# A decoder kernel on eight cores: two DMA queues at the start, an identity built on GpSimd, early memsets, the step bias first in its PSUM bank, and a new stream order

## The chip, the cores and the metric

The kernel runs on the 8 cores of one Trainium2 chip, each on 4 of 32 batch entries and without talking to the others. The metric is the device time in microseconds of the slowest core. Runs before the change took 184.06, 183.8 and 182.42 us, median 183.8.

## The reference

Two decoder layers on x of shape (32, 64, 128), float32, each with a mixer, a cross attention and a mixture of experts, every part with a layer norm in front and a residual behind. Cut to the parts that the change touches, the first mixer is

```
combined = norm(x) @ in_proj_w;  u, x_gate = split(combined)
u = silu(conv3(u) + conv_b)
delta, b, c = split(u @ x_proj_w)
delta = softplus(delta @ dt_proj_w + dt_proj_b);  a = -exp(A_log)
h_t = exp(delta_t * a) * h_(t-1) + delta_t * b_t * u_t          # 16 states, scanned over 64 tokens
y_t = sum over states of h_t * c_t;  y = (y + u * D) * silu(x_gate);  out = y @ out_proj_w
```

After it come: cross attention with 16 heads of 64 on the context with a padding mask, 8 experts of width 256 with the best two taken; then in layer 1 self attention with rotary positions, cross attention, and 8 experts of width 512 with the best two.

## The kernel before

Each core has 256 tokens in two streams of 128 (t = 0 and 1, two batch entries each). Tokens lie on partitions for norms and softmax, features for projections. PSUM is used by bank: stream 0 has banks 0 to 3, stream 1 banks 4 to 7, named `at(t, i)`.

Every engine has its program written out by hand, with semaphores between them. SP issues all weights as a few packed tensors in the order of use (`load`, L401, and x at L403); ACT issues the bias row `b_dt` and the mask (L837, L838). The front end is common to both streams: statistics of x on VectorE (L924 to L926), a power on GpSimd (L863), the normalised x (L931), its transposes through an identity that comes with the pack `lead` (L439), `in_proj`, `fuse_steps` (the product of two step weights), `turn_ctx` (transposed context), a convolution on VectorE (L1150, L1151), and `steps_of`: the step sizes in bank 3 for stream 0, one bias matmul for each half, and B and C, which `steps_of` on VectorE splits into three bfloat16 parts (L957 to L961). ACT makes the softplus of the steps as Abs, Exp, Ln (L763 to L767). Then VectorE writes delta (L964) and du (L965).

The scan takes two states at a time, 8 steps for a stream. For each, TensorE spreads B and C rows over the partitions (`spread`), ACT makes decays (L755), VectorE multiplies (L940) and scans (L948), GpSimd weighs with C (L882), and TensorE adds through the identity (`add_states`). Before, B rows are in `at(t, 0)` and y in `at(t, 3)`.

After the front end each engine calls `run`, which goes through the steps of `program(t)` of the two streams in turns: `TURNS` says for each engine how many steps of one stream come before the other's next. `WARM` gives the matmuls on zeros put ahead of some steps to keep TensorE busy.

## Time and profile before

| | us |
|---|---|
| Median of 3 runs (lowest, highest) | 183.8 (182.42, 184.06) |
| Profiled execution, its own time | 183.57 |
| Its span on the slowest core, core 3 | 181.8 |
| Spans of the eight cores | 179.0, 179.6, 179.7, 181.8, 178.6, 180.0, 181.5, 178.9 |
| Mean granted clock of the eight | 0.99, 0.99, 0.991, 0.953, 0.99, 0.991, 0.962, 0.99 |
| Busy on core 3: TensorE, VectorE, ACT, GpSimd | 159.1, 120.8, 71.8, 37.4 |

The span runs from the first to the last instruction of a core. The time of the execution is longer by what lies around it. The granted clock is a share of TensorE's full speed. A busy share is an average over stages that are bound by different engines, so it is read by stage. All weights, 12 MB, are loaded in the first 41 us.

### The profile page before, as it was taken

To read this page: it belongs to the slowest core of one execution; us is meant where nothing else is said; L and a number is where in the kernel's file an instruction comes from. 1 tells how busy PE (TensorE), PEld (TensorE's weight loads), DVE (VectorE), ACT (ScalarE), POOL (GpSimd) and SP (SyncE) were. 2 spreads that over 40 slices of the span, in tenths; PEclk is the share of its full clock that TensorE was granted. 3 is DMA by queue.
4 is the path that set the end of the run, shared out by engine and by line. 5 is a ranking of instruction groups with operands and counts; after the bars stand their busy time and mean duration, and the time that the engine had idled before them with its cause. 6 is when DMAs were issued, how large, how long until landed. Compare 5 with 4: busy or idle time off the path is not lost.

```text
span 181.8 us, 3639 instructions; the slowest of 8 cores (178.6 to 181.8 us)
## 1 busy us (share of the span) xinstructions
PE 159.1 (88%) x1415; PEld 124.8 (69%) x1415; DVE 120.8 (66%) x323; ACT 71.8 (40%) x184; POOL 37.4 (21%) x50
## 2 busy tenths in 40 slices
PE   7698789985899859898999997898788899999994
PEld 2377556673688537577999985445446498998994
DVE  2445799699999653652979999865263592676552
ACT  2165896337868114624223220115322173371120
POOL 1500165251576424061200020200202100100000
PEclk9879975999579999999999999999999999999999
...
DMA packets 2195, 12.47 MB, mean 69 GB/s; under 512 B 377, under 2 KB 1026, under 8 KB 1666
## 3 DMA queue, kind: packets, MB, share of 16 engines
...
q8 instruction: 11, 0.18, 0.4%
...
q14 instruction: 6, 0.05, 0.1%
HBM read 12.11 MB, written 0.13 MB: 67 GB/s over the span
## 4 chain that ended last, share of the span: by engine, by line
PE 42%; issue 20%; DVE 11%; POOL 3%; ACT 2%; DVEq 0%; POOLq 0%
PE ps L425 40%; DVE swept L948 2%; POOL rstd L863 2%; DVE ps L940 2%; DVE xn L931 1%; PE ps L439 1%; POOL x_res L871 1%; POOL swept L882 1%; DVE scores L1015 1%; DVE row_max L1012 1%; ACT scores L791 1%; ACT probsT L795 1%; DVE stats L924 1%; ACT early L799 1%; PE ps L591 0%
## 5 line engine op out<-in xcount | busy, mean ns | idle before, releaser
L425 PE MATMUL ps<-xT,pack_moe 128*128 128x128 f32 x256 | 33.1, 277 | 0.0
L425 PEld LDWEIGHTS ps<-xT,pack_moe 128*128 128x128 f32 x256 | 30.6, 192 | 0.6 <-issue 0.5
L882 POOL TENSOR_TENSOR swept<-swept,c_copy 128x512 f32<-128x512 f32 x16 | 20.3, 1269 | 32.3 <-DVE swept L948 31.6
L425 PE MATMUL ps<-pack_moe,swept 128*128 128x128 f32 x192 | 26.2, 279 | 0.7 <-DVE x_res L1128 0.6
L425 PE MATMUL ps<-warm 128*128 128x512 bf16 x83 | 24.0, 407 | 1.2 <-DVE warm L1136 1.2
L425 PEld LDWEIGHTS ps<-pack_moe,swept 128*128 128x128 f32 x192 | 23.3, 192 | 1.6 <-issue 1.2
L755 ACT ACTIVATE decay<-late,pack_mamba 128x128 f32<-128x128 f32 x64 | 19.8, 391 | 3.7 <-DVE late L966 3.7
L425 PE MATMUL ps<-swept,pack_lead 128*128 128x256 f32 x64 | 19.8, 456 | 1.4 <-POOL swept L882 1.4
L948 DVE TENSOR_TENSOR_SCAN swept<-decay,ps 128x512 f32<-128x512 f32 x16 | 19.5, 1221 | 2.0 <-ACT decay L755 0.8
L863 POOL TENSOR_TENSOR rstd<-var_eps,half 128x1 f32<-128x1 f32 x12 | 6.6, 549 | 67.2 <-DVE var_eps L926 67.2
L425 PEld LDWEIGHTS ps<-swept,pack_lead 128*128 128x128 f32 x64 | 13.6, 225 | 6.5 <-POOL swept L882 3.6
L1128 DVE SCALAR_TENSOR_TENSOR x_res<-ps,gate,x_res 128x128 f32<-128x128 f32 x32 | 10.9, 348 | 8.3 <-PE ps L425 7.7
L737 ACT COPY xT<-ps 128x128 f32<-128x128 f32 x12 | 3.2, 265 | 29.5 <-PE ps L439 29.5
L425 PEld LDWEIGHTS ps<-warm 128*128 128x128 bf16 x83 | 8.3, 108 | 8.0 <-issue 3.1
L827 ACT ACTIVATE swept<-ps,pack_moe 128x128 f32<-128x128 f32 x32 | 9.0, 382 | 11.1 <-PE ps L425 11.1
L940 DVE TENSOR_TENSOR ps<-late,ps 128x512 f32<-128x512 f32 x16 | 11.1, 692 | 2.2 <-PE ps L425 1.8
L822 ACT ACTIVATE gated<-ps 128x256 f32<-128x256 f32 x16 | 6.0, 382 | 14.8 <-PE ps L425 14.8
L795 ACT COPY probsT<-ps 128x1024 f32<-128x1024 f32 x6 | 6.1, 1010 | 11.5 <-PE ps L591 11.5
L425 PEld LDWEIGHTS ps<-bc_split,sel 96*128 96x128 bf16 x64 | 5.1, 116 | 6.1 <-DVE ps L940 4.7
L439 PE MATMUL ps<-pack_lead,xn 128*128 128x128 f32 x12 | 3.9, 325 | 6.1 <-DVE xn L931 6.0
L425 PE MATMUL ps<-bc_split,sel 96*128 96x128 bf16 x64 | 6.2, 254 | 3.4 <-DVE ps L940 3.4
L1110 DVE TENSOR_SCALAR swept<-ps,pack_moe 128x128 f32<-128x128 f32 x32 | 8.9, 341 | 0.0
...
## 6 DMA issues: line engine op xcount, KB each, us to landing
...
pack_mamba<-in_mamba SPq DMA_DIRECT2D x1, 673.0 KB, 7.8
...
```

The source lines that it names most:

```text
L425: return pe.matmul(out_ap, lhsT, rhs, start=start, stop=stop)
L439: pe.transpose(at(t, norm_bank(l), P), xn[:, t, :], ident).then_inc(xnT_done[t], 1)
L755: ins = act.activation(decay[:, s % RING, i, c, :], delta[:, c, cols(t)], ACT.Exp, scale=a_neg[:, c, n:n + 1])
L795: act.copy(probsT[:, t].rearrange("p h q -> p (h q)"), banks(t, probs_bank(k))).then_inc(pT_ready[t], 1)
L822: act.activation(gated[:, t, e % RING, :], at(t, e % RING, C0 * P), ACT.Tanh, scale=0.5).then_inc(tanh_done[t], 1)
L827: ins = act.activation(hidden[:, t, e % RING, c, :], at(t, bank_slot(m, e) % RING)[:, c * P:(c + 1) * P], ACT.Relu, bias=b_1[:, e, c:c + 1])
L863: pool.tensor_tensor(rstd[:, t:t + 1], var_eps[:, t:t + 1], half[:, t:t + 1], ALU.pow).then_inc(rstd_ready[t], 1)
L882: pool.tensor_tensor(weighed[:, s % RING], state[:, s % RING], c_rows, ALU.mult).then_inc(hc_done[t], 1)
L940: dve.tensor_tensor(at(t, 2).rearrange("p (i c t) -> p i c t", i=PAIR, c=NC), du[:, :, cols(t)].unsqueeze(1).to_broadcast([P, PAIR, NC, P] ...
L948: dve.tensor_tensor_scan(state[:, s % RING].rearrange("p i c t -> p (i c t)"), decay[:, s % RING].rearrange("p i c t -> p (i c t)"), at(t, 2),
L1110: ins = dve.tensor_scalar(hidden[:, t, e % RING, c, :], at(t, bank_slot(m, e) % RING)[:, c * P:(c + 1) * P], b_1[:, e, c:c + 1], 0.0, ALU. ...
L1128: dve.scalar_tensor_tensor(x_res[:, t, :], at(t, 3, D), gate[:, t, e:e + 1], x_res[:, t, :], ALU.mult, ALU.add).then_inc(acc_done[t], 1)
```

## The change

- `lead` is gone. The convolution weights go with `w_in`; `mamba` is cut into `steps` (the two step weights) and the rest. ACT issues `w_in`, the smaller `mamba`, `b_dt` and the mask; SP issues x, `steps`, context and the others.
- The identity is a tile of its own, made on GpSimd by a memset of ones and a select. The V memsets come before the power instead of after it.
- On TensorE the step bias of stream 0 is put into bank 0 right after `in_proj` (`step_bias`), with a wait for the small loads, ahead of the fused weight. `step_inputs` (B and C) then come before `step_rates`. The context is transposed after that, and its copy on ACT comes after the softplus.
- On VectorE `y_sum` and `a_neg` come after the split of B and C.
- B rows are now in `at(t, 3)`, and y in `at(t, 0)`; stream 1's first spread also waits for its delta.
- `TURNS` has other numbers for all four engines.

TensorE's order in the front end, from the first warm matmuls to the scan, before (`early` holds the bias row, and as weight the fused one; `pack_lead` the identity; `bc_split` the split B and C):

```order
L425 MATMUL ps<-warm 128x512 x3
L425 MATMUL ps<-xT,pack_w_in 128x256 x4
L425 MATMUL ps<-pack_mamba 128x256 x4
L455 MATMUL ps<-pack_lead,ctx_in 128x128 x2
L425 MATMUL ps<-early 128x128
L425 MATMUL ps<-u_act,early 128x128 x2
L425 MATMUL ps<-early 128x128
L425 MATMUL ps<-u_act,early 128x128 x2
L425 MATMUL ps<-u_act,pack_mamba 96x128 x2
L425 MATMUL ps<-ctxT,pack_keys 128x256 x4
L425 MATMUL ps<-bc_split,sel 128x128 x8
```

The same place now:

```order
L424 MATMUL ps<-warm 128x512 x3
L424 MATMUL ps<-xT,pack_w_in 128x256 x4
L424 MATMUL ps<-early 128x128 x2
L424 MATMUL ps<-pack_steps 128x256 x4
L424 MATMUL ps<-u_act,pack_mamba 96x128 x2
L424 MATMUL ps<-u_act,early 128x128 x4
L454 MATMUL ps<-ident,ctx_in 128x128 x2
L424 MATMUL ps<-bc_split,sel 128x128 x8
L424 MATMUL ps<-ctxT,pack_keys 128x256 x6
```

The two bias matmuls went from among the step matmuls to before the fused weight, B and C to before the rates, the context and the first keys to behind them.

GpSimd's order at the start, before (`ISA` is an instruction that the compiler sets ahead of the next one):

```order
L897 MEMSET half 128x2
L898 MEMSET early 1x128
L863 ISA
L863 TENSOR_TENSOR rstd<-var_eps,half 128x1 x2
L903 MEMSET V_0 128x576
L903 MEMSET V_1 128x576
L906 MEMSET V_0 64x32
```

The same place now:

```order
L911 MEMSET half 128x2
L912 MEMSET early 1x128
L913 MEMSET ident 128x128
L915 ISA
L915 AFFINE_SELECT ident<-ident 128x128
L917 MEMSET V_0 128x576
L917 MEMSET V_1 128x576
L920 MEMSET V_0 64x32
L920 MEMSET V_1 64x32
L920 MEMSET V_0 64x32
L920 MEMSET V_1 64x32
L877 TENSOR_TENSOR rstd<-var_eps,half 128x1 x2
```

The power of both streams now stands behind the identity and all V memsets.

TensorE's order in the late attention part before (`scores` are the probabilities to transpose, `pack_attn,xT` and `pack_attnx,xT` output projections, `V_1,probsT` the values, L439 the transposes after a norm):

```order
L658 MATMUL ps<-pack_lead,xn 128x128
L425 MATMUL ps<-warm 128x512 x5
L425 MATMUL ps<-pack_attn,xT 128x128
L591 MATMUL ps<-pack_lead,scores 128x128 x8
L425 MATMUL ps<-warm 128x512 x2
L439 MATMUL ps<-pack_lead,xn 128x128
L425 MATMUL ps<-V_1,probsT 64x18 x16
L425 MATMUL ps<-warm 128x512 x2
L425 MATMUL ps<-xT,pack_attnx 128x128
L658 MATMUL ps<-pack_lead,xn 128x128
```

The same place now (those transposes at L438):

```order
L667 MATMUL ps<-ident,xn 128x128
L600 MATMUL ps<-ident,scores 128x128 x8
L424 MATMUL ps<-warm 128x512 x5
L424 MATMUL ps<-pack_attn,xT 128x128
L424 MATMUL ps<-V_1,probsT 64x18 x16
L424 MATMUL ps<-warm 128x512 x2
L438 MATMUL ps<-ident,xn 128x128
L667 MATMUL ps<-ident,xn 128x128
L424 MATMUL ps<-warm 128x512 x2
L424 MATMUL ps<-pack_attnx,xT 128x128
L424 MATMUL ps<-warm 128x512 x2
```

One stream's output projection and next norm moved behind the other stream's transposes.

The diff, cut:

```diff
 
 
 PACKS = {
-    "lead": (("ident", P), ("w_conv", NC * 3), ("b_conv", NC)),
-    "w_in": (("w_in", 2 * DI),),
-    "mamba": (("w_xd", NC * DI), ("w_dt", NC * DI), ("w_xbc", NC * 3 * 2 * N), ("a_log", NC * N), ("d_par", NC), ("k_scan", K_SCAN)),
+    "w_in": (("w_in", 2 * DI), ("w_conv", NC * 3), ("b_conv", NC)),
+    "steps": (("w_xd", NC * DI), ("w_dt", NC * DI)),
+    "mamba": (("w_xbc", NC * 3 * 2 * N), ("a_log", NC * N), ("d_par", NC), ("k_scan", K_SCAN)),
     "shape": (("k_shape", K_SHAPE), ("w_out", NC * D)),
     "keys0": (("w_kv0", 2 * HP * P),),
     "attnx": (("w_qkvx", 3 * D), ("b_qkx", 2), ("bvx", D), ("w_px", D), ("box", D)),
...
     "tensor": (
-        1, 2, 1, 3, 4, 1, 1, 1, 1, 1, 1, 1, 4, 1, 1, 3, 1, 1, 1, 3, 1, 8, 5, 1, 1, 1, 3, 3,
...
+        2, 3, 2, 1, 2, 1, 3, 4, 4, 1, 1, 3, 1, 1, 1, 3, 1, 8, 5, 1, 1, 1, 3, 3, 4, 1, 2, 3,
...
                 sp.dma_start(packs[group][:], a[group]).then_inc(loaded[group], 16)
 
             sp.dma_start(x_in[:], a["x"]).then_inc(x_loaded, 16)
-            load("lead")
-            load("w_in")
-            load("mamba")
+            load("steps")
             sp.dma_start(ctx_in[:], a["ctx"]).then_inc(ctx_loaded, 16)
             load("keys0")
             load("shape")
...
                 ins.then_inc(inproj_done, 1)
 
             def fuse_steps():
-                pe.wait_ge(loaded["mamba"], 16)
+                pe.wait_ge(loaded["steps"], 16)
                 for m in range(NC):
                     for c in range(NC):
                         ins = mm(ps[:, 7, m * DI:(m + 1) * DI], w_xd[:, c, m * P:(m + 1) * P], w_dt[:, c, :], c == 0, c == NC - 1)
                 ins.then_inc(inproj_done, 1)
 
-            def steps_of(t):
-
-                if t == 0:
-                    pe.wait_ge(ones_set, ROW)
-                    pe.wait_ge(small_loaded, 32)
-                    pe.wait_ge(wstep_ready, 1)
-                    pe.wait_ge(u_ready, NC)
-                z = ps[:, (3, 7)[t], 0:NC * P]
+            def step_bias(t):
                 for m in range(NC):
-                    mm(z[:, m * P:(m + 1) * P], b_dt[:, m * P:(m + 1) * P], ones_row, True, False)
+                    mm(ps[:, (0, 7)[t], m * P:(m + 1) * P], b_dt[:, m * P:(m + 1) * P], ones_row, m == 0, False)
+
+            def step_rates(t):
+                for m in range(NC):
                     for c in range(NC):
-                        ins = mm(z[:, m * P:(m + 1) * P], w_step[:, c, m * P:(m + 1) * P], u_act[:, c, cols(t)], False, c == NC - 1)
-                if t == 0:
-                    ins.then_inc(z_done[t], 1)
+                        ins = mm(ps[:, (0, 7)[t], m * P:(m + 1) * P], w_step[:, c, m * P:(m + 1) * P], u_act[:, c, cols(t)], False,
+                                 m == NC - 1 and c == NC - 1)
+                return ins
+
+            def step_inputs(t):
                 bc = ps[0:96, 2, 0:P] if t == 0 else ps[0:96, 7, 2 * P:3 * P]
                 for c in range(NC):
                     ins = mm(bc, w_xbc[:, c, :], u_act[:, c, cols(t)], c == 0, c == NC - 1)
-                if t == 1:
-                    ins.then_inc(z_done[t], 1)
+                return ins
+
+            def steps_of(t):
+
+                if t == 0:
+                    pe.wait_ge(loaded["mamba"], 16)
+                    pe.wait_ge(u_ready, NC)
+                    step_inputs(t).then_inc(bc_done[t], 1)
+                    pe.wait_ge(wstep_ready, 1)
+                    step_rates(t).then_inc(z_done[t], 1)
+                    turn_ctx()
                 else:
-                    ins.then_inc(bc_done[t], 1)
+                    step_bias(t)
+                    step_rates(t)
+                    step_inputs(t).then_inc(z_done[t], 1)
 
 
             def keys0(_, u):
...
                 if g == 0:
                     pe.wait_ge(split_ready[t], 1)
                 if g == 0 and t == 1:
+                    pe.wait_ge(delta_ready[t], 1)
 
                     pe.wait_ge(v0_ready, 2 * NP)
                 if g >= 1:
                     pe.wait_ge(bu_done[t], 2 * g)
                 for i in range(2 * PAIR):
                     n = 2 * PAIR * g + i
-                    ins = mm(at(t, 0)[:, i * P:(i + 1) * P], sel[:, n:n + 1].to_broadcast([96, P]), bc_split[:, cols(t)])
+                    ins = mm(at(t, 3)[:, i * P:(i + 1) * P], sel[:, n:n + 1].to_broadcast([96, P]), bc_split[:, cols(t)])
                 ins.then_inc(b_spread[t], 1)
                 if g >= 1:
                     pe.wait_ge(c_copied[t], g)
...
 
                 pe.wait_ge(hc_done[t], s + 1)
                 for i in range(PAIR):
-                    ins = mm(at(t, 3, NC * P), ident, weighed[:, s % RING, i].rearrange("p c t -> p (c t)"), s == 0 and i == 0,
+                    ins = mm(at(t, 0, NC * P), ident, weighed[:, s % RING, i].rearrange("p c t -> p (c t)"), s == 0 and i == 0,
                              s == STEPS - 1 and i == PAIR - 1)
                 ins.then_inc(y_added[t], 1)
 
...
 
             pe.wait_ge(warm_ready, 1)
             fill(bank(2), WARM_START)
-            pe.wait_ge(loaded["lead"], 16)
+            pe.wait_ge(ones_set, IDENT)
             for t in range(STREAMS):
                 norm(t, 0)
             fill(bank(2), WARM_NORM)
             in_proj()
+            pe.wait_ge(ones_set, ROW)
+            pe.wait_ge(small_loaded, 32)
+            step_bias(0)
             fuse_steps()
-            turn_ctx()
             fill(bank(5), WARM_CONV)
             run("tensor", {"keep_warm": keep_warm, "steps": steps_of, "spread": spread, "add": add_states, "keys0": keys0, "values_c": values_of_context, "context": context, "gate_y": gate_y, "norm": norm, "queries0": queries0,
                  "scores0": scores0, "probs": probs, "values0": values0, "out0": out0, "project1": project1, "queries_x": queries_x,
...
             def steps_of(t):
                 act.wait_ge(z_done[t], 1)
                 e = dt_e[:, :, cols(t)]
-                act.activation(e, ps[:, (3, 7)[t], 0:NC * P].rearrange("p (c t) -> p c t", c=NC), ACT.Abs).then_inc(soft_step[t], 1)
+                act.activation(e, ps[:, (0, 7)[t], 0:NC * P].rearrange("p (c t) -> p c t", c=NC), ACT.Abs).then_inc(soft_step[t], 1)
                 act.wait_ge(soft_step[t], 1)
                 act.activation(e, e, ACT.Exp, scale=-1.0).then_inc(soft_step[t], 1)
                 act.wait_ge(soft_step[t], 2)
                 act.activation(e, e, ACT.Ln, bias=1.0).then_inc(soft_step[t], 1)
+                if t == 0:
+                    act.wait_ge(inproj_done, 5)
+                    act.copy(ctxT[:], ps[:, 4, 0:T]).then_inc(ctxT_ready, 1)
 
             def context(t, k):
                 if k == 0:
...
 
 
             act.preload_act_table_set("silu_and_others")
+            act.dma_start(packs["w_in"][:], a["w_in"]).then_inc(loaded["w_in"], 16)
+            act.dma_start(packs["mamba"][:], a["mamba"]).then_inc(loaded["mamba"], 16)
             act.dma_start(b_dt, a["b_dt"]).then_inc(small_loaded, 16)
             act.dma_start(mask_in[:], a["mask"].partition_broadcast(P)).then_inc(small_loaded, 16)
             for t in range(STREAMS):
                 norm(t, 0)
-            act.wait_ge(loaded["lead"], 16)
+            act.wait_ge(loaded["w_in"], 16)
             for c in range(NC):
                 act.wait_ge(inproj_done, c + 1)
                 act.activation(u_conv[:, c, :], ps[:, 2 + c, 0:T], ACT.Identity, bias=b_conv[:, c:c + 1],
...
                 act.wait_ge(conv_done, c + 1)
                 act.activation(u_act[:, c, :], u_conv[:, c, :], ACT.Silu).then_inc(u_ready, 1)
             act.preload_act_table_set("natural_log_exp_and_others")
-            act.wait_ge(inproj_done, 5)
-            act.copy(ctxT[:], ps[:, 4, 0:T]).then_inc(ctxT_ready, 1)
             act.wait_ge(loaded["mamba"], 16)
             act.activation(a_exp[:], a_neg, ACT.Exp).then_inc(a_exp_ready, 1)
             run("scalar", {"steps": steps_of, "context": context, "decay": decays, "keys0": copy_keys0, "copy_c": copy_c, "norm": norm, "queries0": queries0, "shift0": lambda t: exps(t, 0), "max1": exps, "probs": probs,
...
 
             pool.memset(half[:], -0.5).then_inc(ones_set, 1)
             pool.memset(ones_row, 1.0).then_inc(ones_set, 1)
-            pool.wait_ge(ones_set, HALF)
-            for t in range(STREAMS):
-                stats_root(t, 0)
+            pool.memset(ident, 1.0).then_inc(ones_set, 1)
+            pool.wait_ge(ones_set, 3)
+            pool.affine_select(ident, ident, [[1, P]], ALU.is_equal, 0.0, base=0, channel_multiplier=-1).then_inc(ones_set, 1)
             for k in range(2):
                 pool.memset(V1[k][:], 0.0).then_inc(ones_set, 1)
             for i, (k, e) in enumerate((k, e) for e in range(2) for k in range(2)):
-                pool.wait_ge(ones_set, 4 + i)
+                pool.wait_ge(ones_set, 6 + i)
                 pool.memset(V1[k][e * S:(e + 1) * S, :, :, e, HD:], 1.0).then_inc(ones_set, 1)
             pool.wait_ge(ones_set, ONES)
+            for t in range(STREAMS):
+                stats_root(t, 0)
             run("gpsimd", {"context": context, "stats": stats_root, "norm": norm, "weigh": weigh, "sum0": sum0})
 
         @block.vector
...
                 dve.tensor_copy(bc_split[32:64, c], bc_res[32:64, c])
                 link(dve.tensor_copy(bc_mid[64:96, c], bc_res[64:96, c]))
                 dve.tensor_tensor(bc_split[64:96, c], bc_res[64:96, c], bc_mid[64:96, c], ALU.subtract).then_inc(split_ready[t], 1)
-                z = ps[:, (3, 7)[t], 0:NC * P].rearrange("p (c t) -> p c t", c=NC)
+                if t == 0:
+                    for k in range(NC):
+                        dve.tensor_scalar(y_sum[:, k, :], u_act[:, k, :], d_par[:, k:k + 1], None, ALU.mult)
+                    dve.wait_ge(a_exp_ready, 1)
+                    dve.tensor_scalar(a_neg, a_exp[:], -1.0, None, ALU.mult).then_inc(setup, 1)
+                z = ps[:, (0, 7)[t], 0:NC * P].rearrange("p (c t) -> p c t", c=NC)
                 dve.wait_ge(soft_step[t], 3)
                 link(dve.scalar_tensor_tensor(delta[:, :, c], z, 0.0, dt_e[:, :, c], ALU.max, ALU.add))
                 link(dve.tensor_tensor(du[:, :, c], delta[:, :, c], u_act[:, :, c], ALU.mult))
```

## Rows read from the trace of the kernel before

**Rows 1.** View of all cores: span of the core, mean granted TensorE clock.
```profile
core 0: 179.0 us, clock 0.990
...
core 3: 181.8 us, clock 0.953
```

**Rows 2.** TensorE by window, core 3: stretch, length, busy (count), granted clock, DMA share, GB/s.
```profile
5.00:10.00 5.00, 3.36 (x10) 0.79 0.91 287
...
20.00:30.00 10.00, 8.06 (x33) 0.75 1.01 344
```

**Rows 3.** The same view of core 0.
```profile
20.00:30.00 10.00, 7.75 (x39) 1.00 0.99 338
```

**Rows 4.** Timeline of core 3, first part: start us, us, engine, line, operation, [idle before <-releaser].
```profile
0.78 0.19 POOL L898 MEMSET early<- 1x128 f32 x1
...
1.20 3.70 PE L425 MATMUL ps<-warm 128*128 128x512 bf16 x9 [1.20 <-DVE warm L1136]
...
3.39 0.29 DVE L924 BATCH_NORM_STATS2 stats<-x_in 128x6 f32<-128x128 f32 x1 [2.25 <-DMA x_in<-in_x]
...
4.24 1.09 POOL L863 TENSOR_TENSOR rstd<-var_eps,half 128x1 f32<-128x1 f32 x2 [3.27 <-DVE var_eps L926]
...
4.83 0.35 DVE L931 TENSOR_SCALAR xn<-x_in,mean_var,rstd 128x128 f32<-128x128 f32 x1
5.28 1.09 POOL L903 MEMSET V<- 128x576 f32 x2
...
5.36 1.09 DVE L931 TENSOR_SCALAR xn<-x_in,mean_var,rstd 128x128 f32<-128x128 f32 x1 [0.18 <-POOL rstd L863]
...
6.43 0.80 POOL L906 MEMSET V<- 64x32 f32 x4
...
7.07 0.30 DVE L1145 TENSOR_SCALAR bias<-mask_in 128x256 bf16<-128x256 uint8 x1 [0.55 <-DMA mask_in<-in_mask]
...
7.92 3.64 PE L425 MATMUL ps<-xT,pack_w_in 128*128 128x256 f32 x8 [0.44 <-DMA pack_w_in<-in_w_in]
```

**Rows 5.** Timeline of core 3, from the fused weight to the first scan.
```profile
11.39 1.89 PE L425 MATMUL ps<-pack_mamba 128*128 128x256 f32 x8
...
13.32 0.69 DVE L1153 COPY early<-ps 128x512 f32<-128x512 f32 x1 [1.50 <-PE ps L425]
...
14.27 0.45 PE L425 MATMUL ps<-early 1*128 1x128 f32 x2 [0.77 <-DVE early L1153]
...
14.44 0.61 DVE L1161 TENSOR_SCALAR y_sum<-u_act,pack_mamba 128x256 f32<-128x256 f32 x2
...
16.46 0.38 ACT L763 ACTIVATE early<-ps 128x256 f32<-128x256 f32 x1 [1.85 <-PE ps L425]
...
16.89 0.29 DVE L957 CAST bc_split<-ps 96x128 bf16<-96x128 f32 x1 [1.75 <-PE ps L425]
...
17.32 0.42 ACT L767 ACTIVATE early<-early 128x256 f32<-128x256 f32 x1
...
18.33 0.42 DVE L964 SCALAR_TENSOR_TENSOR late<-ps,early 128x256 f32<-128x256 f32 x1
...
20.76 1.22 DVE L948 TENSOR_TENSOR_SCAN swept<-decay,ps 128x512 f32<-128x512 f32 x1 [0.81 <-ACT decay L755]
```

**Rows 6.** Timeline of core 0, the same two places.
```profile
7.61 1.99 PE L425 MATMUL ps<-xT,pack_w_in 128*128 128x256 f32 x8 [0.18 <-DMA pack_w_in<-in_w_in]
...
19.58 1.22 DVE L948 TENSOR_TENSOR_SCAN swept<-decay,ps 128x512 f32<-128x512 f32 x1 [0.81 <-ACT decay L755]
```

**Rows 7.** View of DMA issues, core 3: size, us from issue to landing.
```profile
pack_mamba<-in_mamba SPq DMA_DIRECT2D x1, 673.0 KB, 7.8
...
pack_w_in<-in_w_in SPq DMA_DIRECT2D x1, 256.0 KB, 6.2
```

**Rows 8.** Timeline of core 3, inside the first scan.
```profile
34.69 0.69 DVE L940 TENSOR_TENSOR ps<-late,ps 128x512 f32<-128x512 f32 x1 [1.65 <-PE ps L425]
```

**Rows 9.** Timeline of core 3, late attention part.
```profile
135.53 1.24 PE L425 MATMUL ps<-warm 128*128 128x512 bf16 x5
```

25 lines of the change are left out of this document (11 added, 14 removed), and 10 rows, old and new, of the table TURNS.

## The prediction, made before the changed kernel was run

> **What bounds the kernel now.** I read the view of all cores first, because the time is that of the slowest. Core 3 takes 181.8 us at a mean clock of 0.953, core 0 takes 179.0 at 0.990 [rows 1]. The granted clock by window says where they part: on core 3 it is 0.79 between 5 and 10 us and 0.75 between 20 and 30, on core 0 it is 1.00 in the second stretch [rows 2, 3]. So core 3 was at 1.2 instead of 2.4 GHz for a part of each.
>
> The timelines then give the serial part before anything can be scanned. Each step waits for one before it: x lands, statistics, a power on GpSimd, a normalisation, a transpose, the input projection at 7.92 us, the fused weight at 11.39, its copy at 13.32, the step matmuls at 14.27, Abs at 16.46, delta at 18.33, the first scan at 20.76 [rows 4, 5]. On core 0 projection and first scan start at 7.61 and 19.58 [rows 6]. From the first scan to the end of the span it is 179.0 - 19.58 = 159.4 us on core 0 and 181.8 - 20.76 = 161.0 on core 3; the difference, 1.6, is the second slow stretch: in the scan VectorE waits 1.65 us for a TensorE spread there [rows 8]. From the first scan on no work is removed by this change, so the change is worth what the first scan gains, if the reordering neither gives nor takes. The profiled execution took 183.57 us, 1.8 more than its span; the median of the runs is 183.8, so a sum against it stands 0.2 too low at most.
>
> **The change, on core 3.** *Power and normalisation.* On GpSimd an identity memset, a select and the six V memsets now stand before the power. Ones are done at 0.97 us; the V memsets cost 1.09 + 0.80 [rows 4]; for the select on 128x128 I take 0.5, like one V memset, and 0.2 for the identity memset, a quarter of the elements: 0.97 + 0.2 + 0.5 + 1.09 + 0.80 = 3.6. The variance releases the power at 4.24 [rows 4], so this is hidden, with 0.6 to spare. The unknown is the select with the instruction that the compiler sets ahead of it. Before, the same instruction stood ahead of the power, within the 3.27 us that GpSimd idled [rows 4]: its price is between 0 and 3.27; I take near 0, since the power began right behind its variance. The second normalisation took 1.09 us beside the V memsets, the first 0.35 without them [rows 4]; that gives 0.74 back. Normalised at 4.83 + 0.35 and 5.36 + 0.35 = 5.7, two transposes of some 0.3, three warm matmuls of 0.81/3: the projection can start at 6.9, if its weight is there.
>
> *Its weight.* It was third on SP and landed 6.2 us after issue, the 673 KB pack behind it 7.8 after issue [rows 7]. It is now first on the ACT queue, issued at about 0.8. Bounds: as quick as x, which was first on its queue and let DVE start at 3.39 (issued at 0.75) [rows 4], or 6.2 us again, 7.0. I take 5.3, twice x for twice the bytes plus the sharing; either end costs at most 0.1. So 6.9 against 7.92, 1.0 sooner. The 512 KB for the fused weight is needed at 9.3: with the 7.8 us of the larger pack it lands at 9.0.
>
> *Clock.* TensorE then has work from 1.20 us on with no gap like the ones of 1 us that preceded the first low stretch. At full clock the projection takes 1.99 instead of 3.64 us [rows 6, 4]. Two bias matmuls (0.45 [rows 5]) follow, then the fused weight at 6.9 + 2.0 + 0.45 = 9.3 (11.39 before), 1.9 us long, copy at 11.2 (13.32 before).
>
> *Steps.* Before, copy end to Abs was 16.46 - 14.01 = 2.45 us with two bias groups of 0.45 in it. Both are gone from there (one bank is opened by the bias, early), so 1.55: copy ends at 11.9, Abs at 13.45. The softplus ends three ACT operations later (16.46 to 17.74, 1.28 [rows 5]), 14.75. On DVE: copy until 11.9, three small operations 0.5 (copy to y_sum at 14.44), then the B and C split, which now has its matmuls ahead of the rates, 1.4 (16.89 to delta at 18.33 [rows 5]) to 13.8, y_sum 0.61 and a_neg some 0.2 to 14.6. These two used to run while DVE waited for TensorE (at 14.44) and end just before the softplus, so they cost 0. Delta at 14.8 against 18.33. Delta to first scan stays 2.43: **17.2 instead of 20.76, 3.55 us sooner** on core 3; core 0 by the same steps 17.0 against 19.58, 2.5. Core 3's gain in parts: 1.0 for the start of the projection, 1.65 for its clock, 0.45 lost and 0.9 won by the bias, and 0.5 because delta waits for the softplus and no longer for the split.
>
> *A wait that is added.* Step bias needs the 32 KB mask's semaphore, stands before the fused weight, and the mask is now fourth on ACT, issued about 0.9 us later behind 420 KB. Before, it was issued at 1.3 and DVE could use it at 7.07, 5.7 us later [rows 4]. DVE needs it before the convolution (8.4), TensorE at 8.9. Bounds: 2.2 + 5.7 = 7.9, and 14: 2.2 + 5.7 + 6.2, if it is served only after the projection's weight. I take 8.5 and cost 0, since all the bytes ahead of it on both queues (1.2 MB) are what core 3 had moved by about 8.5 at its 287 GB/s after 5 us [rows 2].
>
> *B rows move to another bank*, so stream 1's first spread waits for delta and not only for the split, two operations of 0.42 later [rows 5]. DVE has the two operations of gate_y to do before it wants the spread: 0. *Scan order.* In scan 0 DVE takes 0.69 + 1.22 us for a step [rows 8, 5] and is the bound, with spreads now ahead of the value projections: 0. Between 0 and the 1.65 of the wait at low clock [rows 8], which I leave in the sum. *Late order.* In the attention part one stream's output projection now comes behind the other's probability transposes (1.04 long) and five warm matmuls (1.24 [rows 9]); between its price of 1.04 + 1.24 = 2.3 lost and the same gained on the other stream; I take 0, as the two streams fill each other's gaps there. *Context copy* on ACT ends before delta: 0.
>
> **Sum.** 183.57 - 3.55 = 180.0, with the slow stretch in the scan kept. The unrounded gains of the sides agree: core 0 would end 2.5 sooner, at 176.5, and is not the slowest. Predicted: **180.0 us**, chance 0.48.
>
> **Rivals.** *A, no slow stretch at all:* then every core is 17.2 to 17.8 + 159.4 = 177 and the time 178.9. For it: fewer gaps in front; against: in scan 0 TensorE gets sparser, as keys come earlier and projections of V later, and on core 3 it was while TensorE had gaps in that scan that the clock fell. Chance 0.15.
>
> *B, the queues share one supply.* The trace shows 287 GB/s between 5 and 10 us with one queue doing nearly all of it [rows 2]. If weights land no sooner, the projection stays at 7.9, the gap and the low clock with it: 0.5 to 1 us is left of the gain, from the bias: 183.0. Chance 0.12. The Trainium skill, "DMA: Bandwidth & Descriptors", section "Issuing engines are not separate DMA queues", says that DMAs started by different engines run on the same 16 DMA engines and interleave, so that a second issuer saves issue time alone. By that rule the sum would be this rival's. Against it stands that the weight also moves ahead of others in order, which needs no bandwidth.
>
> *C, the mask is late (the slower side).* TensorE and DVE both stand at the mask. From the mask the rest is bias 0.45, fused weight 1.9 and all that follows to the scan, 17.2 - 8.9 = 8.3 us. It costs 1 us for each 1 us after 8.9, and breaks even on core 3 at 20.8 - 8.3 = 12.5. At the upper bound, 14: scan at 22.3, span 22.3 + 161.0 = 183.3, time 185.1. Half of the way, at 12, it is 183.1. For it: the last on its queue; against: it is small. Chance 0.13, most of it slower.
>
> *D, GpSimd is late.* With 3.27 for the compiler's instruction the power starts at 6.9, projection 9.6, scan 19.9, time 182.7. Chance 0.07.
>
> *E, the late order costs its 2.3:* 182.3. Chance 0.05.
>
> **Range and chances.** A measurement of this kernel tells about 1%, 1.84 us, from no change: faster means under 181.96. Faster: forecast, A, and 0.06 of C and D: 0.69. Same: B, E and a little of D: 0.18. Slower: 0.13. The range leaves out the worse half of C and the best of A: 178.3 to 183.1.
>
> **What would show it.** The second normalisation at 0.35 us; the projection at 6.5 to 7.0; no clock below 1.00 before 15 us on any core; Abs at 13 to 14; the first scan at 17.0 to 17.8 on the undisturbed cores, and 159.4 us from there to the end. The forecast is wrong if TensorE idles between projection and bias (C), if the power starts after 5 us (D), if DVE waits for spreads in scan 0 on most cores, or if the distance from first scan to end moves by more than 1 us.

## The result, and the profile after

| | before | changed |
|---|---|---|
| median, us (lowest, highest), 4 runs each | 183.34 (182.42, 184.06) | 187.88 (187.58, 189.24) |
| profiled execution, us | 183.57 | 187.58 |
| its span on the slowest core | 181.8 (core 3) | 185.9 (core 5) |

The ratio is 1.0265 with an interval of 1.0191 to 1.0339: 2.7% slower, where 2.1% faster was forecast. In some executions the cores of one or both dies run at a mean clock of 0.80 to 0.88 and take 11 to 17 us longer; every span and event below is of cores above 0.93 (six of the eight in the profiles of e6, e7 and e16), and every time and ratio of executions without slowed cores.

All cores (span, mean granted clock) of the changed kernel. Seven are slow, core 6 is not:

```profile
core 0: 185.1 us, clock 0.963
...
core 5: 185.9 us, clock 0.963
core 6: 180.3 us, clock 0.991
```

The timeline of core 5 (start, length, engine, line, operation, [idle before <- what ended it]). PE is TensorE, DVE VectorE, ACT ScalarE and POOL GpSimd; SPq and ACTq are the instructions with which SyncE and ScalarE issue transfers:

```profile
1.24 0.29 POOL L915 TENSOR_SCALAR_AFFINE_SELECT ident<-ident 128x128 f32<-128x128 f32 x1
...
2.17 0.44 SPq L402 DMA_DIRECT2D pack_keys<-in_keys  x1
2.36 0.35 ACTq L854 DMA_DIRECT2D mask_in<-in_mask  x1
...
4.69 0.29 DVE L940 BATCH_NORM_STATS2 stats<-x_in 128x6 f32<-128x128 f32 x1 [3.50 <-DMA x_in<-in_x]
...
5.54 1.08 POOL L877 TENSOR_TENSOR rstd<-var_eps,half 128x1 f32<-128x1 f32 x2 [2.15 <-DVE var_eps L942]
...
6.66 0.35 DVE L947 TENSOR_SCALAR xn<-x_in,mean_var,rstd 128x128 f32<-128x128 f32 x1 [0.17 <-POOL rstd L877]
...
8.61 2.51 PE L424 MATMUL ps<-xT,pack_w_in 128*128 128x256 f32 x8
...
13.44 0.29 DVE L1166 TENSOR_SCALAR bias<-mask_in 128x256 bf16<-128x256 uint8 x1 [6.30 <-DMA mask_in<-in_mask]
...
13.55 1.19 PE L424 MATMUL ps<-early 1*128 1x128 f32 x4 [2.43 <-DMA mask_in<-in_mask]
...
14.66 3.78 PE L424 MATMUL ps<-pack_steps 128*128 128x256 f32 x8
...
18.48 0.69 DVE L1174 COPY early<-ps 128x512 f32<-128x512 f32 x1 [2.82 <-PE ps L424]
...
20.82 0.39 ACT L774 ACTIVATE early<-ps 128x256 f32<-128x256 f32 x1 [3.17 <-PE ps L424]
...
24.57 1.22 DVE L964 TENSOR_TENSOR_SCAN swept<-decay,ps 128x512 f32<-128x512 f32 x1 [0.81 <-ACT decay L766]
```

Up to the second normalisation only x is late: 4.69 instead of 3.39 [rows 4]. Then VectorE stands for 6.30 us and TensorE for 2.43, both at the mask, issued at 2.36 as the fourth transfer of ScalarE and usable 11 us later. Behind it the step bias takes 1.19 for 0.45 in [rows 5] (of a group half the size) and the fusion 3.78 for 1.89. The first scan comes at 24.57 instead of 20.76. The chain of waits (start, length, what) says it in two rows:

```profile
2.36 11.05 DMA mask_in<-in_mask
13.55 7.25 PE ps L424 x24
```

On core 6 the mask lands 1.6 sooner, after a wait of only 0.81 us of TensorE, and the bias and fusion behind it are short, as the timeline of core 6 shows:

```profile
11.80 0.29 DVE L1166 TENSOR_SCALAR bias<-mask_in 128x256 bf16<-128x256 uint8 x1 [4.64 <-DMA mask_in<-in_mask]
11.92 0.68 PE L424 MATMUL ps<-early 1*128 1x128 f32 x4 [0.81 <-DMA mask_in<-in_mask]
...
12.53 1.99 PE L424 MATMUL ps<-pack_steps 128*128 128x256 f32 x8
...
20.24 1.22 DVE L964 TENSOR_TENSOR_SCAN swept<-decay,ps 128x512 f32<-128x512 f32 x1 [0.81 <-ACT decay L766]
```

TensorE by window (stretch, length, busy, granted clock, DMA share, GB/s), first core 5, then core 6: one falls to 1.2 GHz behind its wait, the other stays at 2.4.

```profile
14.00:16.00 2.00, 2.00 (x7) 0.50 0.95 317
```

```profile
12.00:14.00 2.00, 2.00 (x11) 1.00 1.00 155
```

The DMA issues of core 5 (size, us to landing) are to be set beside [rows 7]. The two weights that the front waits for come sooner than before; x took 2.6 us on core 3 before and 2.0 to 2.6 on all its cores, now 2.8 to 3.9:

```profile
pack_keys<-in_keys SPq DMA_DIRECT2D x1, 1024.0 KB, 10.5
...
pack_steps<-in_steps SPq DMA_DIRECT2D x1, 512.0 KB, 7.0
...
pack_w_in<-in_w_in ACTq DMA_DIRECT2D x1, 260.0 KB, 4.0
pack_mamba<-in_mamba ACTq DMA_DIRECT2D x1, 161.0 KB, 7.2
x_in<-in_x SPq DMA_DIRECT2D x1, 128.0 KB, 3.9
```

In the medians over the eight cores, the first scan came at 20.20 before and comes at 24.05 now, 3.85 later. The stretch from there to the end went from 159.4 to 160.6, another 1.2.

### The profile page after: what moved, and what is told of

Same layout as the page of the kernel before. It is cut to its first block, busy times and chain, and to the rows that moved or that the text cites. A ratio compares the mean times of both kernels' runs of the same rounds, so it can differ in the third digit from the quotient of the medians.

```text
span 185.9 us, 3642 instructions; the slowest of 8 cores (180.3 to 185.9 us)
## 1 busy us (share of the span) xinstructions
PE 159.7 (86%) x1415; PEld 124.6 (67%) x1415; DVE 120.4 (65%) x323; ACT 72.4 (39%) x184; POOL 37.8 (20%) x52
## 4 chain that ended last, share of the span: by engine, by line
PE 49%; issue 20%; DVE 13%; DMA 6%; ACT 6%; POOL 4%; ACTq 1%; DVEq 0%; POOLq 0%
PE ps L424 47%; DMA mask_in<-in_mask 6%; DVE swept L964 5%; DVE ps L956 3%; POOL swept L896 2%; POOL rstd L877 2%; ACT decay L766 1%; DVE xn L947 1%; PE ps L438 1%; POOL x_res L885 1%; DVE row_max L1033 1%; DVE scores L1036 1%; ACT scores L805 1%; ACT probsT L809 1%; ACT early L813 0%
## 5 line engine op out<-in xcount | busy, mean ns | idle before, releaser
L424 PE MATMUL ps<-warm 128*128 128x512 bf16 x83 | 25.1, 422 | 1.2 <-DVE warm L1157 1.2
L964 DVE TENSOR_TENSOR_SCAN swept<-decay,ps 128x512 f32<-128x512 f32 x16 | 19.5, 1220 | 2.0 <-ACT decay L766 0.8
L424 PE MATMUL ps<-swept,ident 128*128 128x256 f32 x64 | 17.2, 407 | 1.6 <-POOL swept L896 1.6
L424 PEld LDWEIGHTS ps<-swept,ident 128*128 128x128 f32 x64 | 11.9, 198 | 5.2 <-POOL swept L896 3.4
L956 DVE TENSOR_TENSOR ps<-late,ps 128x512 f32<-128x512 f32 x16 | 11.1, 692 | 2.4 <-PE ps L424 1.7
L805 ACT ACTIVATE scores<-scores 128x1024 f32<-128x1024 f32 x6 | 6.3, 1055 | 9.9 <-DVE scores L1073 6.2
L424 PE MATMUL ps<-bc_split,sel 96*128 96x128 bf16 x64 | 5.4, 232 | 5.2 <-DVE ps L956 4.6
L424 PEld LDWEIGHTS ps<-bc_split,sel 96*128 96x128 bf16 x64 | 4.2, 104 | 7.6 <-DVE ps L956 6.0
```

The source lines that it names most:

```text
L424: return pe.matmul(out_ap, lhsT, rhs, start=start, stop=stop)
L805: act.activation(scores[:, t, :], scores[:, t, :], ACT.Exp).then_inc(exp_done[t], 1)
L956: dve.tensor_tensor(at(t, 2).rearrange("p (i c t) -> p i c t", i=PAIR, c=NC), du[:, :, cols(t)].unsqueeze(1).to_broadcast([P, PAIR, NC, P] ...
L964: dve.tensor_tensor_scan(state[:, s % RING].rearrange("p i c t -> p (i c t)"), decay[:, s % RING].rearrange("p i c t -> p (i c t)"), at(t, 2),
```

## The experiments

The table collects all of them. Times of events are medians over the cores of the profiled execution. "Core span" is the median span of a core over all executions (28 to 122 spans for each kernel). The trials were made on several chips, and the kernel before, run beside them, differs by 0.4 between them, so a difference of spans across trials is good to about that. Within one trial it parts kernels better than the time of the slowest core.

| kernel | x used | projection | mask used | fusion | first scan | core span | ratio to before [interval] |
|---|---|---|---|---|---|---|---|
| before (spans beside the four trials) | 3.17 | 7.94 | 6.72 | 10.83 | 20.20 | 179.6 to 180.0 | 1 |
| changed, first profile | 4.20 | 7.50 | 13.23 | 14.46 | 24.05 | 185.0 | 1.0265 [1.0191, 1.0339] |
| changed, again (e12) | 4.31 | 8.00 | 13.14 | 14.20 | 23.80 | 185.1 | 1.0243 [1.0162, 1.0323] |
| mask and b_dt first on ScalarE (e1) | 3.46 | 9.57 | 7.77 | 13.91 | 23.18 | 183.3 | one run, 186.88 us |
| waits for the mask later (e2) | 4.04 | 7.41 | 13.40 | 9.18 | 19.05 | 180.1 | two runs, 184.39 and 185.52 us, no ratio |
| weights on SyncE (e3) | 3.09 | 6.81 | 7.31 | 9.52 | 17.23 | 178.2 | 0.9743 [0.9665, 0.9821] |
| the same again (e13) | 3.33 | 6.94 | 7.00 | 9.41 | 17.13 | 178.05 | 0.9842 [0.9779, 0.9905] |
| changed, old order tables (e4) | 4.63 | 8.13 | 13.86 | 15.08 | 26.37 | 186.0 | 1.0184 [1.0092, 1.0275] |
| e3 with old order tables (e14) | 3.49 | 6.99 | 7.00 | 9.52 | 19.83 | 179.95 | 0.9979 [0.9928, 1.003] |
| e3 with the bias late (e15) | 3.29 | 7.01 | 11.81 | 9.19 | 17.27 | 178.1 | 0.9831 [0.974, 0.9923] |
| before, w_in on ScalarE (e5) | 4.14 | 8.44 | 8.93 | 11.34 | 20.81 | 180.4 | 1.0091 [0.9919, 1.0262] |
| before, identity on GpSimd (e6) | 3.21 | 7.67 | 6.65 | 10.15 | 19.63 | 179.95 | one run, 183.53 us |
| w_in on SyncE, mask ahead of mamba (e7) | 3.17 | 6.55 | 7.19 | 9.48 | 17.20 | 178.0 | 0.9887 [0.9718, 1.0055] |
| mask and b_dt on SyncE (e16) | 4.28 | 7.47 | 6.74 | 9.96 | 17.68 | 178.75 | one run, 181.54 us |
| changed, TensorE kept busy (e17) | 4.06 | 7.69 | 12.97 | 14.07 | 22.20 | 182.95 | 1.0207 [1.0086, 1.0329] |

The theory is that the mask's place in ScalarE's queue is the loss, and that a low clock behind the wait adds to it. Its rivals are the load on two queues at once (x late, weights slow) and the new order tables.

**Mask first on its queue (e1).**

```diff
-            act.dma_start(packs["w_in"][:], ...); act.dma_start(packs["mamba"][:], ...)
             act.dma_start(b_dt, ...); act.dma_start(mask_in[:], ...)
+            act.dma_start(packs["w_in"][:], ...); act.dma_start(packs["mamba"][:], ...)
```

> The changed kernel, but ACT issues the bias row and the mask first and then w_in and the small mamba pack. Mask theory: the whole loss is that 33 KB landing after 11 us, with TensorE and VectorE standing at it. Then the wait at the step bias is gone, the bias follows the projection, and the time falls by 4 us or more from 187.9, to about 182.5 (181 to 184). Rival, the queues: x and w_in share the DMA engines, x still lands about 1.3 us late, and that and the low clock behind it carry the loss: 185.5 or more. Rival, the order table: no more than 1 us is won: 186.9 or more.

The mask is used at 7.77, but the time expected from that, 182.5, is missed: the one run took 186.88, and the core span fell by only 1.8. So the mask's wait is not the whole loss as long as the rest of the queue stays as it is. The wait has moved to the projection, as the timeline of core 1 shows:

```profile
9.63 3.78 PE L424 MATMUL ps<-xT,pack_w_in 128*128 128x256 f32 x8 [2.50 <-DMA pack_w_in<-in_w_in]
```

w_in, issued at 1.74 instead of 0.82, landed 7.8 us after its issue instead of 4.0. TensorE again idles over 2 us and again runs at half clock behind it (3.78 for eight matmuls). In neither of the two orders tried did this queue bring both in time.

**The waits put later (e2).** Bias and mask's use go behind the fusion.

```diff
-            pe.wait_ge(small_loaded, 32); step_bias(0)      # ahead of fuse_steps()
+            pe.wait_ge(small_loaded, 32); step_bias(0)      # ahead of step_rates(0)
```

> The changed kernel with all DMA issues as they are, but nobody stands at the mask early: the step bias comes right before the rates, behind the fused weight and B and C, and VectorE turns the mask into the bias after the copy of the fused weight. Mask theory: the mask still lands at 11.5 to 13.5 us, but the fused weight starts behind the projection near 11 and the convolution near 10; first scan at 19.5 to 21 us, time 183 to 184.5. Queue rival: the time stays above 186 since x, w_in and the clock are as before.

The fusion comes at 9.18 instead of 14.46 with the mask as late as ever (13.40), and the fusion's clock does not fall (1.89 us long on core 1). The bias, at 13.45, now holds only the step rates; about 5 of the 7 us by which the first scan is later than with one queue (e3, below) are back. That separates wait from landing. A core on which the mask was used only at 15.21 had its first scan at 22.30, so it still decides. The two runs took 184.39 and 185.52 us, one inside and one above the 183 to 184.5 expected; the first scan is sooner than the 19.5 to 21 expected.

**Weights on SyncE behind x (e3, and again as e13).**

```diff
+            load("w_in")
             load("steps")
+            load("mamba")
...
-            act.dma_start(packs["w_in"][:], ...)
-            act.dma_start(packs["mamba"][:], ...)
```

> The changed kernel with the weights back on SP in the order x, w_in, steps, mamba and only the bias row and the mask on ACT. Mask theory: same as with the mask first, 182 to 183. Queue theory on top of it: x lands near 3.3 us again instead of 4.7, the power starts near 4.2 and not at 5.5, w_in by 6 us, so the first scan comes at 17 to 18 us and the time is 180 (179 to 181.5), my forecast. If the order table costs by itself, 1 us more than that.

> w_in and mamba issued by SyncE behind x and steps; ScalarE issues only b_dt and the mask; all else as in the changed kernel. Theory M: the mask lands by 8.3, step bias at 8.3 to 9.1, first scan step 17.0 to 17.7, spans 176.7 to 178.7, time 0.967 to 0.982 of the kernel before, 5 to 8 us under the changed kernel on this chip. If the chip of the earlier call had favoured it, the ratio lies over 0.985.

Two trials agree, on core spans of 178.2 and 178.05; the median times are 180.4 and 180.9 us, against 189.08 for the changed kernel beside the second. The second ratio, 0.9842, is just above the 0.967 to 0.982 expected. The timeline of core 3 (e13) is the front that the prediction described, step for step:

```profile
6.74 1.89 PE L426 MATMUL ps<-xT,pack_w_in 128*128 128x256 f32 x8
...
7.05 0.29 DVE L1166 TENSOR_SCALAR bias<-mask_in 128x256 bf16<-128x256 uint8 x1 [1.40 <-DMA mask_in<-in_mask]
...
8.56 0.71 PE L426 MATMUL ps<-early 1*128 1x128 f32 x4
...
9.20 1.99 PE L426 MATMUL ps<-pack_steps 128*128 128x256 f32 x8
...
11.23 0.69 DVE L1174 COPY early<-ps 128x512 f32<-128x512 f32 x1 [1.22 <-PE ps L426]
...
13.17 0.38 ACT L776 ACTIVATE early<-ps 128x256 f32<-128x256 f32 x1 [1.17 <-PE ps L426]
...
16.92 1.22 DVE L964 TENSOR_TENSOR_SCAN swept<-decay,ps 128x512 f32<-128x512 f32 x1 [0.81 <-ACT decay L768]
```

So the loss comes with the distribution of the transfers, and the rest of the change is a gain. With its weights left on one queue the change is faster than the kernel before by 1.6 and 2.6% in the two trials (both intervals lie below 1, between 0.9665 and 0.9905).

**Old order tables (e4; with the one queue, e14).** `TURNS` of the kernel before, in the changed kernel and in e3:

```diff
-        2, 3, 2, 1, 2, 1, 3, 4, ...
+        1, 2, 1, 3, 4, 1, 1, 1, ...
```

> The changed kernel with the four order tables of the kernel before. If the new tables neither give nor take, 187.9 within 0.7. Rival, the tables cost: in the second execution profile, on the core with an undisturbed clock, the scan part is 0.6 us longer than before (160.0 from first scan to end against 159.4); then 0.6 to 1.5 us is won here: 186.4 to 187.3.

> The changed kernel as it is, beside the kernels of the same call, so that they share one chip. Theory M (the mask, issued as the last of ScalarE's transfers, lands late and TensorE and VectorE wait for it): the profile again has the mask's first use on VectorE at 11.8 to 13.6, the step bias on TensorE 0.1 behind it, and the first scan step at 20.2 to 24.6; time about 2.0 to 3.5% over the kernel before. Theory T (the new order tables are what costs): the same time, so this run alone doesn't part them; against the first trial with the old order tables (1.018 [1.009, 1.028] of the kernel before) T says this one is slower than that by 1 us or more, M says equal or faster by up to 1.8 us, since the old order brought the first scan step about 1.8 later behind Abs.

> The one-queue version with the order tables of the kernel before. Theory M (order tables worth little, the transfers decide): the front is that of the one-queue version up to Abs (13.2 to 14.0); the first scan step comes 5.5 behind Abs instead of 3.7, so at 18.7 to 19.5; time 1.5 to 2 us over the one-queue version, 182 to 183. Theory T (the new tables cost late in the kernel): it is equal to or faster than the one-queue version, 178 to 180.5, with the stretch from the first scan step to the end shorter by 1.5 us or more. A third outcome, 184 or more, would say that the new tables carry most of the gain.

In the medians the old tables bring the first scan 2.6 to 2.7 us later: 26.37 for 23.80 and 19.83 for 17.13. Not all of that is theirs. In e4 the first scan comes 5.5 us behind Abs on every core, for 3.74 in the changed kernel: that is the 1.8 which the second of these expectations names. The rest is the mask, which was used 0.7 later in that profile (13.86 for 13.14). In time e4 took 189.6 us, above what was expected of either outcome (187.9 or less, within 0.7), but it isn't told apart from the changed kernel, as the intervals of the ratios overlap. In e14 three cores have the same 5.5, and five have 6.0 to 7.4, so its first scan is later than the 18.7 to 19.5 expected. With the one queue the tables are worth 1.9 us of core span (179.95 to 178.05), and without them the whole gain over the kernel before is gone. The timeline of core 1 of e14 shows what exceeds the 1.8:

```profile
16.14 2.94 PE L426 MATMUL ps<-ctxT,pack_keys 128*128 128x256 f32 x8 [2.03 <-DMA pack_keys<-in_keys]
...
18.88 1.06 PE L426 MATMUL ps<-bc_split,sel 96*128 96x128 bf16 x8
...
19.55 0.70 DVE L956 TENSOR_TENSOR ps<-late,ps 128x512 f32<-128x512 f32 x1 [3.29 <-PE ps L426]
```

In the old order the key projection stands ahead of the first spread, and on this core it waits for its own weight; VectorE, with du done, stands for 3.29 us. In the new one the spread is at 13.81 in e13, ahead of the keys.

**One queue, no wait for the mask (e15).** e2's edit on e3.

> The one-queue version with the step bias put behind the causal convolution (TensorE does the fusion products straight behind the projection) and the mask's use on VectorE behind the copy of the fused weights, so nothing of the front waits for the mask. Theory M: fusion begins when the projection ends and its pack has landed, at 8.5 to 9.0 instead of 9.25 to 10.0; the copy ends 0.5 sooner; the first scan step 0.2 to 0.6 sooner; time 0 to 0.6 us under the one-queue version. If the steps pack, not the mask, ends the wait ahead of the fusion, no change (within 0.3). If the bias in front of the first step products becomes the late one, 0.3 to 0.6 slower.

No change: 178.1 against 178.05, first scan 17.27 against 17.13. The fusion begins 0.2 sooner in the median, and the bias, moved to just ahead of the rates, gives that back.

**Two queues in the kernel before (e5); its GpSimd part alone (e6).**

```diff
-            load("w_in")                                    # e5, SyncE
+            act.dma_start(packs["w_in"][:], a["w_in"])      # e5, ahead of b_dt and mask
```

```diff
-    "lead": (("ident", P), ("w_conv", NC * 3), ("b_conv", NC)),      # e6
+    "lead": (("w_conv", NC * 3), ("b_conv", NC)),                    # e6; memset and select on GpSimd, V memsets behind them
```

> The kernel before, with one edit: w_in is issued by ScalarE ahead of b_dt and the mask instead of by SyncE. Theory M (a mask behind a big transfer of the same queue lands late, and a second loaded queue also slows x): x is used at 4.0 to 4.8 instead of 3.2 to 3.6; the mask, behind 256 KB instead of 421, lands at 9 to 11 instead of 7.1, and the projection or the step bias waits for it; first scan step later by 0 to 2, time 1 to 2% over the kernel before. Rival B (two queues cost x its time and nothing else): x 1 later, the projection up to 1 later, time 0 to 0.6% over. Rival P (a second queue helps, and only the mask's place was wrong): w_in lands 0.5 to 1 sooner, time 0.3% or more under.

> The kernel before, with the identity built on GpSimd, the memsets of V and of the paddings put early, and the lead pack without the identity (4 KB instead of 68); queues and order tables as before. This is the part of the change that the prediction priced at: normalisation of the second half of x 0.74 sooner (its 1.09 memset leaves VectorE's path), projection up to 1.0 sooner if w_in, behind 64 KB less, lands at 5.3 to 5.6. Expected: projection at 6.9 to 7.3 instead of 7.6 to 7.9, first scan step 0.5 to 1.0 sooner, time 0.3 to 0.5% under the kernel before. Rival D (GpSimd's identity is late): first transpose at 6.0 or later, time at or over the kernel before.

e5: x comes 1.0 later, the mask 2.2 later with 257 KB ahead of it on its queue, the first scan 0.6 later; its ratio doesn't tell it from the kernel before. Its w_in lands in 3.0 to 4.3 us instead of 5.9 to 6.6, and that is of no use, since x is late. e6: the second normalisation is 0.35 long, as forecast, yet the projection is only 0.3 sooner, because w_in now ends the wait on five of the six cores, as the timeline of core 4 shows:

```profile
7.66 0.70 PE L426 MATMUL ps<-xT,pack_w_in 128*128 128x256 f32 x2 [0.48 <-DMA pack_w_in<-in_w_in]
```

The first scan is 0.6 sooner (19.63 for 20.20), at the low end of the 0.5 to 1.0 expected, but the core span is not shorter than that of the kernel before (179.95, for 179.6 beside it).

**Which transfers share a queue (e7, e16).**

```diff
             sp: x, steps, ctx, ...      act: w_in, mamba, b_dt, mask     # changed
+            sp: x, w_in, steps, ctx     act: b_dt, mask, mamba           # e7
+            sp: x, b_dt, mask, steps    act: w_in, mamba                 # e16
```

> The changed kernel with w_in moved to SyncE between x and steps, and ScalarE's transfers in the order b_dt, mask, mamba: two queues are kept, the mask is ahead of the big transfer on its own. Theory M: mask 7 to 8.5, x 0.3 to 0.8 later than with one queue because 161 KB instead of 421 go beside it, steps 0.5 sooner; first scan step 17.2 to 18.2; time within 1 us of the one-queue version (181 to 182). If any load on the second queue is what costs (B), x at 4.6 or later and time 182.5 or more. If it is faster than the one-queue version by 0.5 or more, a second queue with small transfers first is the better front.

> The changed kernel with b_dt and the mask issued by SyncE, between x and steps; ScalarE issues w_in and mamba alone. This takes the mask's lateness away and keeps the load beside x. Theory M: the mask lands by 8.5, x is still used at 4.0 to 4.7 (as in the changed kernel), the projection at 7.1 to 8.6, the step bias right behind it; TensorE has no long idle stretch there, so the low clock in the fusion goes; first scan step 18 to 20; time 182 to 184, of the 7 to 8 us between the changed kernel and the one-queue version 5 to 6 are back and the 1 to 2 left are x's. Rival B (the queues' shared supply is the main cost): 185.5 or more with the mask landed by 9.

e16 is the sharpest of all: it moves two issues of 33 KB together, and the core span falls from 185.1 to 178.75. With them SyncE's issues behind them come 0.8 us later (steps at 2.05 instead of 1.24). On core 5 of its timeline x is at 3.76 (4.28 in the median, as late as in the changed kernel), and the mask is there before the projection:

```profile
1.70 0.35 SPq L406 DMA_DIRECT2D mask_in<-in_mask  x1
...
6.30 0.29 DVE L1166 TENSOR_SCALAR bias<-mask_in 128x256 bf16<-128x256 uint8 x1
...
6.95 1.93 PE L426 MATMUL ps<-xT,pack_w_in 128*128 128x256 f32 x8
...
8.81 0.71 PE L426 MATMUL ps<-early 1*128 1x128 f32 x4
```

Of the 7.1 us between changed and one queue the mask's place is 6.35 (6.05 if each is taken against the kernel before on its own chip); x and the rest of the load on two queues are the 0.7 that is left. That is more for the mask and less for x than the 5 to 6 and 1 to 2 expected. e7, in the same trial as e16, is 0.75 shorter and has its first scan 0.5 sooner. It equals the one queue (178.0; 17.20; runs of 180.88 and 181.4): a second queue helps nothing here even with its small transfers first.

**The clock behind the wait (e17).**

```diff
             in_proj()
+            fill(bank(5), 12)
             pe.wait_ge(ones_set, ROW)
```

> The changed kernel with 12 more throw-away 128x512 bf16 matmuls on TensorE between the projection and the step bias, in the time in which it waits for the mask; the mask lands as late as before (11.8 to 14.8). They take 12 x 0.22 = 2.6 at the clock of 1.00. Theory K (of the loss behind the mask's landing, the low clock after TensorE's idle stretch is a part of its own): granted clock 1.00 in the fusion, bias to fusion 0.6 instead of 1.1, fusion to copy 2.0 instead of 3.8, first scan step at 11.3 - 4.9 = 8.4 behind the mask instead of 10.8 to 11.1, i.e. at 20.2 to 22.5; median undisturbed core span 183 instead of 185.1, time 1.5 to 2.5 under the changed kernel (1.005 to 1.018 of the kernel before). Rival L (the clock falls there whatever TensorE does, and the wait alone costs): fusion 3.8 as before, time 1.02 to 1.03 of the kernel before. If the fillers run past the mask on some cores, those are up to 0.5 later in the bias.

The mask is as late as before (12.97), the first scan is 1.6 to 1.9 sooner and the core span 2.15 (182.95). The fillers ended before the mask came on some cores and not on others, so one profile holds both cases. Timeline of core 0, where the matmuls reach the mask:

```profile
10.55 2.75 PE L424 MATMUL ps<-warm 128*128 128x512 bf16 x12
...
13.23 0.71 PE L424 MATMUL ps<-early 1*128 1x128 f32 x4
...
13.87 1.99 PE L424 MATMUL ps<-pack_steps 128*128 128x256 f32 x8
...
21.59 1.22 DVE L965 TENSOR_TENSOR_SCAN swept<-decay,ps 128x512 f32<-128x512 f32 x1 [0.81 <-ACT decay L767]
```

and of core 3, where they do not:

```profile
9.46 2.75 PE L424 MATMUL ps<-warm 128*128 128x512 bf16 x12
14.44 0.68 PE L424 MATMUL ps<-early 1*128 1x128 f32 x4 [2.23 <-DMA mask_in<-in_mask]
15.05 3.09 PE L424 MATMUL ps<-pack_steps 128*128 128x256 f32 x8
```

From mask to first scan it is 8.5 us on core 0 and 9.7 on core 3; without fillers, in the first profile of the changed kernel, it was 10.7 to 11.1, and 8.4 on core 6 (9.7 to 11.3 in e12). The fusion takes 1.99 on the five cores 0, 2, 5, 6 and 7. So the low clock there belongs to TensorE's idle stretch (theory K), and is worth some 2 us. The time did not clearly fall, and that part of the expectation is missed: 188.59, for 187.88 and 189.08 of the changed kernel, with a ratio of 1.0207 whose interval includes that of no gain. A likely reason is that the time needs only one of eight cores with a late mask; that was not tested.

## Why the prediction was wrong

**The step that failed is "A wait that is added".** It had the mechanism, named the fourth place on the queue, and put bounds of 7.9 and 14 on the landing. It then took 8.5 and a cost of 0. Measured: 13.23 in the median, 11.80 to 13.48. The reason given was that the 1.2 MB ahead of it on both queues would be moved by 8.5. For most of what it counted that nearly holds: on core 5 w_in landed at 4.8, steps at 8.2, mamba at 8.4 and the context at 9.6 (issue plus the time to landing). But the count leaves out the 1024 KB of keys. SyncE issued them at 2.17, ahead of the mask at 2.36; they landed at 12.7 and the mask at 13.4. With them 2.2 MB were ahead, and at the forecast's own 287 GB/s that is 8.5 + 3.7 = 12.2, an estimate that still is 1 us short. The rows of before held only the ends of the range (5.7 us for a mask with 1 KB ahead of it, 6.2 for the third transfer of a queue), so both ends belonged in the sum.

**The price of that wait (rival C) was undersized.** "From the mask ... 17.2 - 8.9 = 8.3 us" is right on core 6 (8.4). On the others it was 10.7 to 11.1, because "no clock below 1.00 before 15 us" fell with it. On core 5 the 7.4 us between the first scan forecast (17.2) and measured (24.57) are: bias start 13.55 for 8.9, 4.65; bias 1.11 for 0.45, 0.66; fusion to copy 3.82 for 1.9, 1.9; the rest 0.2. Rival C gave 185.1 for a landing at 14, so 184.5 for the 13.44 of core 5; with the 2.8 on top by which its distance to the scan was short (11.1 for 8.3) that is 187.3, against 187.58 measured. Its chance of 0.13 and the range's end of 183.1 were too low: of the whole forecast, this was the term with the widest bounds, 6 us.

**x was not looked at.** The forecast let x start at 3.39 as before. It starts about 1.0 later (4.20 for 3.17), and in e16, without the mask's wait, that costs 0.7. With it "no gap like the ones of 1 us" fell too: on cores 4 to 6 TensorE stood 0.9 to 1.4 us ahead of the transposes and the projection took 2.5 to 2.6 instead of 1.93, although the rows there give a granted clock of 1.00. Core 1, which stood 1.28, kept the 1.93, so the cause of this is open. The working weighed rival B only for w_in, which came sooner, at 4.8 instead of the 5.3 taken. The Trainium skill, "DMA: Bandwidth & Descriptors", section "Issuing engines are not separate DMA queues", says that transfers from different issuers interleave on the same DMA engines. The x of e5 and of the changed kernel agree with it: from issue to landing w_in gained 2 to 2.5 us, and x was used 1 later. The 183.0 that rival B worked out is 4.9 below the 187.9 measured, as it has no term for the mask.

**What held.** The power was hidden (GpSimd's select took 0.29 for 0.5 taken, memsets done before 3.5) and the second normalisation took 0.35. In e13, without the mask's wait, the median core has the projection at 6.94 (6.9 forecast), fusion 9.41 (9.3), Abs 13.39 (13.45) and first scan 17.13 (17.2). Two sizes are off, and that the sum still comes out is luck. Four bias matmuls take 0.64 from bias to fusion, as the 0.45 of [rows 5] was for half of them, so the copy begins at 11.45 and not at 11.2; and from the copy's end to Abs it is 1.25 where 1.55 was taken. The time of e13, 180.6 in its profile for 180.0 forecast, is in part luck too: the slow stretch between 20 and 30 us that the sum kept is gone on all cores, as in rival A, yet core 5, the slowest, still takes 161.5 from the first scan on, where 161.0 was kept.

**From the first scan to the end** 159.4 us were kept, and 161.0 on the slowest core. Before, the median core had 159.4 and the least 159.35; the changed kernel has 160.6 and 159.65 (161.3 on core 5), the one-queue version 160.8 and 159.7. So of the 3.1 us that the latter wins up to the scan, 1.4 is given back on the median core, which is more than the 1 us that the prediction allowed. Old and new order tables give the same 160.8, so "scan order" and "late order" at cost 0 aren't what is wrong with it. e6, with the tables and queues of before, has 160.4.

Part of it can be located. In the profiles of the kernel before and of e13 every core is at 1.2 GHz for a stretch between 40 and 60 us, and the mean granted clock there takes two values. TensorE by window, core 0 before and core 1 of e13:

```profile
40.00:60.00 20.00, 16.45 (x146) 0.91 0.02 9
```

```profile
40.00:60.00 20.00, 16.90 (x141) 0.83 0.02 6
```

Before, the six cores with 0.91 take 159.35 to 159.5 us from the first scan on, and the two with 0.83 take 160.3 and 161.0. In e13 the three with 0.91 take 159.7 to 160.1, and the five with 0.83 take 160.2 to 161.6. So the lost time goes with the longer stretch on more cores; why more cores fall into it stays open.

The order tables' own entry, 0, was wrong in a place that was not looked at: with the new code they carry 1.8 us up to the first scan on every core, and up to 3.7 where the keys' weight is late or their matmuls run at half the clock (e4, e14). The forecast had counted that in its 2.43 from delta to scan without knowing it.

**Open: why the mask lands so late.** That its place decides is shown (e16), what about the place is not. The mask was used at 6.7 to 7.3 with 1 KB ahead of it on its queue, 8.9 with 257 (e5) and 13.2 with 422. But its issue also moved behind larger transfers of the other queue, and the landings follow those. In e5 SyncE issued 673 KB just ahead of it; they landed at 8.0 to 9.7, and the mask was used 0.2 to 0.9 behind them on every core. In the changed kernel it is the 1024 KB of keys, landed at 12.5 to 13.2. Over the five profiles with these queues (after, e12, e4, e2, e17) the mask was used 0 to 1 us behind the keys' landing on 36 of 40 cores. The `mamba` pack parts the two readings once. It has the same 260 KB ahead of it on ScalarE's queue in the changed kernel and in e16. In the first it is issued together with steps on SyncE and lands 0.1 to 0.3 behind them, at 8.2 to 9.0; in e16 steps is issued 0.8 later and `mamba` lands at 4.5 to 5.5, as on core 5:

```profile
pack_mamba<-in_mamba ACTq DMA_DIRECT2D x1, 161.0 KB, 3.3
```

So the bytes ahead on the own queue alone don't set a landing; e16 also takes the two small transfers from behind `mamba`, so even this is no clean proof. The run that would settle it, the changed kernel with the keys issued behind the mask, was not made.
